# Four graph layers on one core: layer 3's softmax on broadcast rows, alpha as a two-operand product with a sum, and a fixed order of operations with other PSUM banks

## What was changed

In layer 3 each graph's column of weights is broadcast before it is turned, so that all 128 partitions hold the row of all weights; maximum and sum are then columns, the exponential is also taken of the column itself, and no turn back is needed. In layer 1 the product and the row sum of `alpha` come from a scalar_tensor_tensor with an accumulator, and the small constant is added in an instruction of its own. The single order for every step is replaced by an explicit list: the operations of the first ten steps and of the last four are each in an order of their own, and steps 10 to 27 share a new order. The PSUM banks are dealt out anew. `scaled3` is written into `y` in place, and `elu_pos` into `x3`.

```diff
-STAGES = 9
+STEADY_FROM, STEADY_TO = 10, 28
...
-        turn1 = psum[:, 2].rearrange("p (c n) -> p c n", c=C)
-        sjrow = psum[:, 3, 0:G * N]
-        mixh = psum[:, 5].rearrange("p (c n) -> p c n", c=C)
-        turn3 = psum[:, 2].rearrange("p (c n) -> p c n", c=C)
-        w3row = psum[0:G, 1, 0:N]
-        w3col = psum[:, 3, 0:G]
+        turn1 = psum[:, 6].rearrange("p (c n) -> p c n", c=C)
+        sjrow = psum[:, 6, 0:G * N]
+        mixh = psum[:, 6].rearrange("p (c n) -> p c n", c=C)
+        turn3 = psum[:, 6].rearrange("p (c n) -> p c n", c=C)
+        w3row = psum[:, 6, 0:G * N]
...
-                    last = pe.transpose(w3row, w3[:, s], ident[:, :])
...
-                    last = pe.transpose(w3col, soft3[:, s], ident[0:G, 0:G])
...
+                for j in range(G):
+                    last = pe.transpose(w3row[:, N * j:N * (j + 1)], w3[:, s, j:j + 1].broadcast_to([N, P]), ident[:, :])
...
-                    last = act.activation(exp3[:, s], w3row, ACT.Exp, bias=negmax3[:, s], accum_out=sum3[:, s])
-                    last = act.activation(w3col_sb[:, s], w3col, ACT.Copy)
+                for j in range(G):
+                    last = act.activation(exp3[:, s, j], row[:, j], ACT.Exp, bias=negmax3[:, s, j:j + 1], accum_out=sum3[:, s, j:j + 1])
+                for j in range(G):
+                    last = act.activation(expcol3[:, s, j:j + 1], w3[:, s, j:j + 1], ACT.Exp, bias=negmax3[:, s, j:j + 1])
...
-                    last = vec.tensor_scalar(soft3[:, s], exp3[:, s], suminv3[:, s], None, ALU.mult)
+                last = vec.tensor_tensor(w3col_sb[:, s], expcol3[:, s], suminv3[:, s], ALU.mult)
...
-                        last = vec.tensor_tensor_reduce(alpha[:, s, j], exp1[:, s, j], adj1[:, s, j], 1.0, ROWSUM_EPS, ALU.mult, ALU.add,
-                                                        accum_out=rowsum1[:, s, j:j + 1])
+                    last = vec.scalar_tensor_tensor(alpha[:, s, j], exp1[:, s, j], 1.0, adj1[:, s, j], ALU.mult, ALU.mult,
+                                                    accum_out=rowsum1[:, s, j:j + 1])
+                last = vec.tensor_scalar(rowsum1e[:, s], rowsum1[:, s], ROWSUM_EPS, None, ALU.add)
...
+            do_turn0_0(0)
+            do_turn0_1(0)
+            do_keyq_hi(0)
...
+            for k in range(STEADY_FROM, STEADY_TO):
+                do_keyq_lo(k - 3)
+                do_v2_hi(k - 7)
+                do_v2_lo(k - 7)
+                do_w3row(k - 8)
+                do_hop10_hi(k - 5)
+                do_val0_lo(k - 3)
+                do_transT(k - 5, s_elu_pos, k - 6)
+                do_hop10_lo(k - 5)
+                do_turn1_0(k - 4, s_exp3, k - 7)
+                do_turn1_1(k - 4)
+                do_wh1row(k - 6)
+                do_hop1_t(k - 5)
+                do_score0(k - 3)
+                do_hop2_hi(k - 4)
+                do_turn3_0(k - 7, s_lo1, k - 3)
+                do_turn3_1(k - 7)
+                do_hop2_lo(k - 4)
+                do_hop0_t(k - 5)
+                do_turn0_0(k - 2, s_exp0, k - 2)
+                do_vqk_hi(k - 7)
+                do_turn0_1(k - 2)
+                do_sjrow(k - 4, s_lo3, k - 6)
+                do_mix0(k - 3, s_x2, k - 4)
+                do_vqk_lo(k - 7)
+                do_val0_hi(k - 2, s_hop2_rest, k - 3)
+                do_mixh(k - 6, s_leaky1, k - 3)
+                do_keyq_hi(k - 2, s_vqk_out, k - 6)
+                do_adjk(k - 7, s_x1, k - 2)
...
+            do_mixh(31)
+            do_v2_hi(31)
+            do_v2_lo(31)
+            do_turn3_0(30)
+            do_turn3_1(30)
+            do_vqk_hi(30)
+            do_vqk_lo(30)
+            do_turn3_0(31)
+            do_turn3_1(31)
+            do_adjk(30)
+            do_vqk_hi(31)
+            do_vqk_lo(31)
+            do_w3row(30)
+            do_adjk(31)
+            do_w3row(31, s_exp3, 31)
```

More of the change, by code:

```diff
@@ L28, with landed @@
 S_COLS = 1031
[L31 to L62, removed]
+def landed(p):
+    return 16 * (p // 2) + 16
 def accumulate(pe, out, terms, start=False, stop=False):
@@ new lines, in _ @@
+            do_rstd0(0)
+            do_norm0_1(0)
+            do_norm0_0(0)
+            do_rstd0(1)
+            do_xb(0)
+            do_xb(1)
+            do_norm0_1(1)
+            do_norm0_0(1)
+            do_att0(0)
+            do_rstd0(2)
+            do_norm0_0(2)
+            do_norm0_1(2)
+            do_xb(2)
+            do_rstd1(0)
+            do_norm1_0(0)
+            do_norm1_1(0)
+            do_att0(1)
+            do_rstd0(3)
+            do_norm0_1(3)
+            do_norm0_0(3)
@@ new lines, in _ @@
+            do_xb(3)
+            do_rstd1(1)
+            do_rstd0(4)
+            do_norm1_1(1)
+            do_norm1_0(1)
+            do_norm0_0(4)
+            do_att0(2)
+            do_rstd0(5)
+            do_rstd2(0)
+            do_xb(4)
+            do_norm0_1(4)
+            do_rstd1(2)
+            do_norm1_1(2)
+            do_norm1_0(2)
+            do_norm0_1(5)
+            do_att0(3)
+            do_norm0_0(5)
+            do_xb(5)
+            do_rstd2(1)
+            do_rstd1(3)
@@ new lines, in _ @@
+            do_norm0_0(7)
+            do_out(0)
+            do_rstd2(3)
+            do_xb(7)
+            do_rstd1(5)
+            do_norm1_0(5)
+            do_norm1_1(5)
+            do_rstd3(2)
+            do_norm3_0(2)
+            do_norm3_1(2)
+            do_att0(6)
+            do_rstd0(8)
+            do_norm0_1(8)
+            do_rstd2(4)
+            do_norm0_0(8)
+            do_xb(8)
+            do_out(1)
+            for k in range(STEADY_FROM, STEADY_TO):
+                do_rstd1(k - 4)
+                do_norm1_0(k - 4)
+                do_norm1_1(k - 4)
+                do_rstd0(k - 1)
+                do_rstd3(k - 7)
+                do_norm0_0(k - 1)
+                do_norm3_0(k - 7)
+                do_norm3_1(k - 7)
+                do_att0(k - 3)
+                do_out(k - 8)
+                do_norm0_1(k - 1)
+                do_rstd2(k - 5)
+                do_xb(k - 1)
@@ new lines, in do_leaky1, with do_exp1 @@
+            def do_leaky1(p):
+                s = p % 2
+                act.wait_ge(s_sjrow, p + 1)
+                row = by_graph(sjrow)
+                for j in range(G):
+                    last = act.activation(leaky1[:, s, j], row[:, j], ACT.Prelu, bias=hop2_cols[:, s, 0, j:j + 1], alpha=SLOPE)
+                last.then_inc(s_leaky1, 1)
+            def do_exp1(p):
+                s = p % 2
+                act.wait_ge(s_leaky1, p + 1)
+                last = act.activation(exp1[:, s], leaky1[:, s], ACT.Exp)
+                last.then_inc(s_exp1, 1)
@@ new lines, in do_leaky2, with do_exp2 @@
+            def do_leaky2(p):
+                s = p % 2
+                act.wait_ge(s_z2, p + 1)
+                last = act.activation(leaky2[:, s], z2[:, s], ACT.Prelu, alpha=SLOPE)
+                last.then_inc(s_leaky2, 1)
+            def do_exp2(p):
+                s = p % 2
+                act.wait_ge(s_max2, p + 1)
+                for j in range(G):
+                    last = act.activation(exp2[:, s, j], leaky2[:, s, j], ACT.Exp, bias=negmax2[:, s, j:j + 1],
+                                          accum_out=sum2[:, s, j:j + 1])
+                last.then_inc(s_exp2, 1)
@@ new lines, in do_att2, with do_mixh_up @@
+            def do_att2(p):
+                s = p % 2
+                act.wait_ge(s_suminv2, p + 1)
+                for j in range(G):
+                    last = act.activation(att2[:, s, j], exp2[:, s, j], ACT.Identity, scale=suminv2[:, s, j:j + 1])
+                last.then_inc(s_att2, 1)
+            def do_mixh_up(p):
+                s = p % 2
+                act.wait_ge(s_mixh, p + 1)
+                last = act.activation(mixh_hi[:, s], mixh, ACT.Copy)
+                last.then_inc(s_mixh_up, 1)
@@ new lines, in do_vqk_out, with do_exp3 @@
+            def do_vqk_out(p):
+                s = p % 2
+                act.wait_ge(s_vqk_lo, p + 1)
+                last = act.activation(vqk_sb[:, s], vqk[:, :, 0:D + QK], ACT.Copy)
+                last.then_inc(s_vqk_out, 1)
+            def do_exp3(p):
+                s = p % 2
+                act.wait_ge(s_max3, p + 1)
+                row = by_graph(w3row)
+                for j in range(G):
+                    last = act.activation(exp3[:, s, j], row[:, j], ACT.Exp, bias=negmax3[:, s, j:j + 1], accum_out=sum3[:, s, j:j + 1])
+                last.then_inc(s_exp3, 1)
@@ new lines, in _ @@
+            do_negmean0(0)
+            do_hi0(0)
+            do_negmean0(1)
+            do_h0(0)
+            do_keyq_out(0)
+            do_kbias(0)
+            do_val0_out(0)
+            do_exp0(0)
+            do_hi0(1)
+            do_negmean0(2)
+            do_h0(1)
+            do_keyq_out(1)
+            do_negmean1(0)
+            do_kbias(1)
+            do_exp0(1)
+            do_hi0(2)
+            do_hi1(0)
+            do_negmean0(3)
```

(364 more changed lines are left out.)

2583 lines of the change are left out of this document (1854 added, 729 removed).

## The computation

```python
def _L1(X, A, Wv, bv, aw, ab, Wk, bk):
    ...
    alpha_matrix = A * jnp.exp(e)
    transition = alpha_matrix / (jnp.sum(alpha_matrix, axis=-1, keepdims=True) + 1e-12)
    ...
def _L3(x, adj_matrix, W_qk, W_v):
    q, k = jnp.split(jnp.einsum('bnd,ed->bne', x, W_qk), 2, axis=-1)
    v = jnp.einsum('bnd,ed->bne', x, W_v)
    scores = jnp.einsum('bnd,bmd->bnm', q, k) * inv_scale
    w = jnp.sum(scores * adj_matrix, axis=-1, keepdims=True)
    w = jax.nn.softmax(w, axis=1)          # over the 128 nodes
    return w * v
...
h = jnp.maximum(_layernorm(x), 0.0); x = x + _L0(h, adj, ...)   # attention with exp
h = jnp.maximum(_layernorm(x), 0.0); x = x + _L1(h, adj, ...)   # two hops over the transition
h = jnp.maximum(_layernorm(x), 0.0); x = x + _L2(h, adj, ...)   # masked softmax attention
h = jnp.maximum(_layernorm(x), 0.0); x = x + _L3(h, adj, ...)
```

## Where the time went without the edit

| What | Value |
|---|---|
| Time, median of 3 (lowest to highest) | 621.66 us (620.97 to 623.71) |
| Time of the profiled execution | 622.63 us |
| Span of the profiled execution | 620.9 us |
| TensorE (PE) busy | 588.0 us, 95% |
| TensorE weight loads (PEld) busy | 556.1 us, 90% |
| VectorE (DVE) busy | 510.7 us, 82% |
| ScalarE (ACT) busy | 430.0 us, 69% |
| GpSimd (POOL) busy | 332.3 us, 54% |

### One profiled run, no edit

How to read it: one execution, slowest core, us unless ns; L and a number is a source line. 1 busy time by engine, 2 the same in 40 slices (tenths; PEclk the granted TensorE clock), 3 DMA queues, 4 the chain that set the end, 5 groups by cost and what they waited for, 6 DMA issues and landing times. The chain is left out here.

```text
span 620.9 us, 12973 instructions
## 1 busy us (share of the span) xinstructions
PE 588.0 (95%) x4200; PEld 556.1 (90%) x4200; DVE 510.7 (82%) x1907; ACT 430.0 (69%) x1253; POOL 332.3 (54%) x424
## 2 busy tenths in 40 slices
PE   5989999999999999999999999999999999999754
PEld 4979999999999999999999999999999999988643
DVE  3478988898898888988988989889888898898841
ACT  2467767777777777777777777777777777777442
POOL 2554655665556656655566566555565665343222
PEclk9999999999999999999999999999999999999976
DMA  7211112110121211101111111011221110011100
GB/s 229 86 44 43 44 43 61 60 51 30 42 61 61 61 61 60 51 29 44 60 61 61 61 60 50 28 45 60 61 61 61 59 35 25 20 35 44 34 18 34
DMA packets 24767, 33.10 MB, mean 53 GB/s; under 512 B 2806, under 2 KB 15484, under 8 KB 24700
## 3 DMA queue, kind: packets, MB, share of 16 engines
q1 hardware_dynamic: 24700, 32.27, 16.7%
HBM read 23.87 MB, written 8.39 MB: 52 GB/s over the span
## 5 line engine op out<-in xcount | busy, mean ns | idle before, releaser
L73 PE MATMUL psum<-w_hi,h_hi 128*128 128x258 f32 (+2 forms) x512 | 165.6, 339 | 4.6 <-DVE w_lo L1012 2.5
L73 PE MATMUL psum<-w_lo,h_hi 128*128 128x258 f32 (+2 forms) x512 | 158.8, 328 | 0.0
L73 PE MATMUL psum<-w_hi,h_lo 128*128 128x258 f32 (+2 forms) x512 | 107.9, 335 | 0.0
L73 PEld LDWEIGHTS psum<-w_hi,h_hi 128*128 128x128 f32 x512 | 97.9, 191 | 11.1 <-DVE w_lo L1012 2.7
L73 PEld LDWEIGHTS psum<-w_lo,h_hi 128*128 128x128 f32 x512 | 98.2, 192 | 5.5
L424 POOL TENSOR_TENSOR rstd<-vareps,minus_half 128x2 f32<-128x2 f32 x32 | 22.1, 692 | 104.5 <-DVE vareps L1117 99.5
L73 PEld LDWEIGHTS psum<-w_hi,h_lo 128*128 128x128 f32 x512 | 75.7, 191 | 1.3
L479 POOL TENSOR_TENSOR y<-scaled,x 128x512 f32<-128x512 f32 x32 | 40.9, 1279 | 60.7 <-ACT scaled L658 60.7
L465 POOL TENSOR_TENSOR xb<-x,value_bias 128x512 f32<-128x512 f32 x32 | 41.0, 1281 | 46.8 <-DVE x L1185 41.8
L1258 DVE CUSTOM_DVE_ANT_0 alpha<-exp,adj 128x128 f32<-128x128 f32 x64 | 39.3, 648 | 22.6 <-ACT exp L664 22.6
L554 ACT ACTIVATE hop_upper<-psum 128x512 fp32r<-128x512 f32 x32 | 19.2, 599 | 43.3 <-PE psum L732 43.3
(11 more groups left out here) (158 smaller groups left out, 1899.9 us busy)
## 6 DMA issues: line engine op xcount, KB each, us to landing
x<-x_in SPq DMA_DIRECT2D x32, 256.0 KB, 3.5
adjT<-adjT_in SPq DMA_DIRECT2D x64, 128.0 KB, 2.2
y_out<-y SPq DMA_DIRECT2D x32, 256.0 KB, 2.4
adj<-adj_in SPq DMA_DIRECT2D x32, 128.0 KB, 2.1
w_all<-weights_in SPq DMA_DIRECT2D x1, 770.0 KB, 7.6
w_all<-weights_in SPq DMA_DIRECT2D x1, 640.0 KB, 7.2
w_setup<-setup_in SPq DMA_DIRECT2D x1, 517.0 KB, 5.6
w_setup<-setup_in SPq DMA_DIRECT2D x1, 514.0 KB, 4.5
```

Of the source, the lines that this page charges most:

```text
L73: last = pe.matmul(out, a, b, start=(start and n == 0), stop=(stop and n == len(steps) - 1))
```

## Measured

Run time went up by 1.4%.

The changed kernel took 631.52 us (median of 4, 630.56 to 631.62) against 622.68 us for the kernel before on the same chip: slower by 8.8 us, ratio 1.0141 with a 95% interval of 1.011 to 1.0171. Its profiled execution took 631.57 us, with a span of 629.7 us.

A forecast was written before the change was run, and what follows sets the result against it. TensorE was taken to bound the middle, so the gain had to come from the two ends: 2 + 9 + 1 - 1.8 - 1, about 9 us, thus 612.5 us, between 603 and 622 us.

The forecast's parts named there:

- The start keeps its wait for the first weights, 2 us come back: First 40 us: TensorE idles 10.1 us; the wait for the first weights stays, some 2 us expected back.
- 8 to 10 us of the end come back, and 1 us by the clock: Last 41 us: interleaving the last pairs returns 8 to 10 of 19.9 idle us, a higher clock about 1 us.
- The middle is nearly neutral, 1.8 us more for TensorE: Middle: each pair loses the turn back (218 ns), gains a second w3 turn (273 ns); 1.8 us more over 32 pairs.
- VectorE gets cheaper at alpha, which moves nothing: Middle: alpha, 702 ns for each of two graphs, gets cheaper; VectorE ends no TensorE wait, so only slack is gained.
- The strongest way to a slower kernel: Bank 6: five results wait for readers, 0.7 us in some 28 full steps adds 19.6 us, about 631 us; slower: chance 0.12.
- the 1 us that the sum had for new short waits: Each step: an estimated 1 us lost in all to new short waits, since bank 6 serves five results.

## Review

### Why the prediction was wrong

The change was forecast to gain 9 us and lost 8.8 us. The main cause is the new order of loads and operations at the two ends, at the start above all, and not the new operations. With the operations changed alone, in the old orders and PSUM banks, the kernel took 618.06 us, 4.6 us less than before (ratio 0.9926, interval 0.991 to 0.9943). All else in the change therefore cost 13.5 us. Of these, 6.4 us hang on one load: with pair 1's `x` issued ahead of the weights and nothing else touched, the changed kernel took 625.11 instead of 631.52 us. Another 2.7 us hang on the drain, the steps from 28 on, in which the pipeline empties: with the order that steps 10 to 27 share run on to the end, it took 628.82 us. With both edits it took 623.17 us, level with the kernel before. The remaining 5.1 us against the operations alone are located, not explained: some 40 products of TensorE are missing in the first 140 us, and a kernel that used the shared order for all steps (625.82 us) was missing them too.

- **The start keeps its wait for the first weights, 2 us come back.** This step failed, and with the wrong sign. The start was priced by the idle time that was there to win, and the new lists were not followed operation by operation. VectorE's new list has three operations on pair 1's `x` ahead of the split of the first weights into a high and a low part, and that `x` is now loaded behind all weights. VectorE stood 8.31 us for it and TensorE 5.4 us behind VectorE. With the three operations moved behind the split, and the loads left late, the kernel took 627.54 us, 4.0 us less. Both facts stood in the diff: the order of the loads and the order of VectorE's list.
- **8 to 10 us of the end come back, and 1 us by the clock.** This step failed too. Nothing of the end came back: of the 8.8 us, 4.3 were lost after 440 us. The prediction took it that interleaving the last pairs fills the waits. In the trace it moved them forward: from 440 to 520 us, where TensorE had been busy for all 80.00 us, it was busy for 78.63, and its idle time up to 580 us was 2.9 us where it had been 2.8. From 440 to 580 us it started 972 products, where it started 987 before the change and 1018 with the shared order run on to the end. The granted clock, in the rows a mean of stretches at its two levels, did come out higher, 0.91 and 0.74 where it had been 0.83 and 0.69, but in an end that was longer; what it gave back no run shows.
- **The middle is nearly neutral, 1.8 us more for TensorE.** Mis-sized, with the wrong sign. A turn is a transpose on TensorE. For each pair the prediction subtracted the 218 ns of the turn of the softmax row back into a column, and added 273 ns for a second turn of layer 3's weights `w3`, 55 ns more in all. Those are the durations on record, whose ends are modelled; what a product costs is by how much the next ones start later. Taken from the starts, the turn back cost 0.29 us and the second turn 0.11 us, so a pair takes some 0.19 us less. In the middle 300 us the operations alone started 2232 products where the kernel before started 2200, which is 4.4 us, 3.2 of them by these turns. The Trainium skill, "Perfetto Trace Analysis", section "Tensor Engine Instruction (MATMUL, LD_WEIGHTS)", says that the end of a TensorE instruction is estimated from its size and a delay of the memory that it reads, and not observed; the trace agrees in so far as 22 turns of 275 ns, 6.05 us, lie in 4.2 us of busy time.
- **VectorE gets cheaper at alpha, which moves nothing.** It hardly got cheaper: a product with its sum took 648 ns on average before and 622 ns after, 288 ns in the median both times, and there is one more instruction for the small constant. That it moves nothing fits, since VectorE ended no wait of TensorE from 140 to 440 us, but the new `alpha` was not run alone.
- **The strongest way to a slower kernel: five results share PSUM bank 6, and TensorE stands for 0.7 us in every full step, 631 us.** The time was met by luck and the mechanism was not: from 140 to 440 us TensorE was busy for 300.00 of 300 us, and started 24 products more than before. With the operations changed alone it started 2232 there, 8 more than with the whole change, so the new orders and banks cost some 1.1 us in the middle, close to the 1 us that the sum had for new short waits.

### What to carry to other kernels

When an engine works through one list, read the new list from the top at the start of the program, and for each operation ask when its data land: an operation that waits for a late load holds up all that stands behind it, also work for another engine that has its data. Price a special order for the end of a pipeline by the waits that it makes and not by the idle time that it could win, and time the operations of a change apart from its order: here 4.6 us of gain were hidden under 13.5 us of loss. Where the bounding engine is busy throughout, compare how many instructions it starts, not how long it is busy; and price one instruction more or less by how far the starts behind it move (0.11 and 0.29 us here), not by its duration on record (273 and 218 ns).

### What was not expected of the hardware

The small turn cost TensorE more than the large one. A second turn of 128 x 128 right behind the first put the next product off by 0.11 us, and a turn of 2 x 2 between full-sized products put them off by 0.29 us, in all 17 passages from 140 to 440 us; on record they last 273 and 218 ns. Why the small one costs so much was not tried. And the custom product with a sum on VectorE and the scalar_tensor_tensor with an accumulator take the same 288 ns in the median on 128 x 128, so their means of 648 and 622 ns come from long ones (28 of 64 before and 20 of 64 after took over 1 us, up to 1135 and 1382 ns), whose cause was not looked for.
